# Linear attention's running sums as TensorE products in both token groups, its output summed token-major in one PSUM bank, and a new order of the work

**Profiler page.** How to read it: one execution, slowest core, us unless ns; L and a number is a source line. 1 busy time by engine, 2 the same in 40 slices (tenths; PEclk the granted TensorE clock), 3 DMA queues, 4 the chain that set the end, 5 groups by cost and what they waited for, 6 DMA issues and landing times.

```text
span 351.5 us, 4738 instructions; the slowest of 8 cores (343.3 to 351.5 us)
## 1 busy us (share of the span) xinstructions
PE 326.0 (93%) x1390; PEld 229.2 (65%) x1390; DVE 237.8 (68%) x648; ACT 145.3 (41%) x349; POOL 166.5 (47%) x177
## 2 busy tenths in 40 slices
PE   6989769569999999999999999999999999999990
PEld 6637524146666756688888765668888876676650
DVE  1469998946888745867554668685756546798444
ACT  3420311261253322657776452254766644243210
POOL 0001696761136653549535773364645535039721
PEclk9569989856999999999999999999999999999997
DMA  7921123331421210212000000543100000036600
GB/s 155 365 81 33 30 60 91 101 93 31 132 109 69 84 61 30 62 30 60 3 0 2 31 17 7 176 156 106 44 0 3 1 2 0 0 114 201 204 0 30
DMA packets 13133, 24.36 MB, mean 69 GB/s; under 512 B 2020, under 2 KB 3428, under 8 KB 12852
## 3 DMA queue, kind: packets, MB, share of 16 engines
q1 hardware_dynamic: 13108, 24.07, 21.9%
HBM read 23.37 MB, written 0.69 MB: 68 GB/s over the span
## 4 chain that ended last, share of the span: by engine, by line
PE 78%; DVE 13%; issue 4%; DMA 2%; ACT 1%; DVEq 1%; POOL 0%; SPq 0%; ACTq 0%; POOLq 0%
PE bank L676 16%; PE bank L289 12%; PE bank L291 12%; PE bank L290 12%; PE bank L629 4%; PE bank L593 4%; PE bank L617 3%; PE bank L592 2%; PE bank L631 2%; DMA wl_raw<-in_w_l 2%; PE bank L534 1%; DVE scratch L1065 1%; DVE scratch L1139 1%; DVE scratch L1101 1%; PE bank L414 1%
## 5 line engine op out<-in xcount | busy, mean ns | idle before, releaser
L1328 POOL TENSOR_TENSOR hid<-hid,row_w 128x512 f32<-128x512 f32 x63 | 80.9, 1291 | 54.2 <-DVE hid L1253 53.9
L873 ACT ACTIVATE hid<-bank 128x512 f32<-128x512 f32 x74 | 44.3, 599 | 86.5 <-PE bank L291 82.5
L289 PE MATMUL bank<-x_hi,ffn_hi 128*128 128x512 f32 x148 | 78.5, 530 | 0.5 <-DVE hid L1255 0.3
L1247 DVE SCALAR_TENSOR_TENSOR hid<-hid,bank 128x512 f32<-128x512 f32 x74 | 50.6, 684 | 35.3 <-ACT hid L873 35.2
L676 PE MATMUL bank<-hid,ffn_dn 128*128 128x512 f32 x148 | 73.4, 594 | 0.0
L291 PE MATMUL bank<-x_hi,ffn_lo 128*128 128x512 f32 x148 | 58.3, 394 | 0.0
L290 PE MATMUL bank<-x_lo,ffn_hi 128*128 128x512 f32 x148 | 58.0, 392 | 0.0
L1335 POOL TENSOR_TENSOR ffn_lo<-raw,ffn_hi 128x512 fp32r<-128x512 f32 (+1 forms) x19 | 27.8, 1464 | 54.8 <-ACT ffn_hi L884 54.8
L1253 DVE TENSOR_TENSOR hid<-bank,hid 128x512 f32<-128x512 f32 x64 | 44.2, 690 | 11.4 <-PE bank L291 9.8
L1316 POOL TENSOR_TENSOR scratch<-scratch 128x128 f32<-128x128 f32 x64 | 30.9, 506 | 25.6 <-DVE scratch L1229 25.6
L289 PEld LDWEIGHTS bank<-x_hi,ffn_hi 128*128 128x128 f32 x148 | 27.9, 188 | 17.7 <-issue 8.8
(11 more groups left out here) (194 smaller groups left out, 542.0 us busy)
## 6 DMA issues: line engine op xcount, KB each, us to landing
row_w<-cw_dram SPq DMA_DIRECT2D x64, 128.0 KB, 3.0
raw<-in_w_ffn SPq DMA_DIRECT2D x18, 256.0 KB, 2.6
row_w<-cw_dram SPq DMA_DIRECT2D x16, 256.0 KB, 3.5
ffn_dn<-in_w_dn SPq DMA_DIRECT2D x1, 1280.0 KB, 10.5
raw<-in_w_l SPq DMA_DIRECT2D x3, 384.0 KB, 3.3
ffn_dn<-in_w_dn SPq DMA_DIRECT2D x1, 1088.0 KB, 12.9
late_sb<-in_late SPq DMA_DIRECT2D x1, 952.0 KB, 7.3
resid<-in_xT SPq DMA_DIRECT2D x2, 256.0 KB, 6.2
```

Of the source, the lines that this page charges most:

```text
L289: nc.tensor.matmul(out_, w_hi, m_hi, start=start, stop=False)
L873: nc.scalar.activation(hid[:, n % HELD, :], f_bank(n, 0)[:], ACT.Tanh, scale=0.5).then_inc(th_ready, 1)
L1247: nc.vector.scalar_tensor_tensor(out=h, in0=h, scalar=1.0, in1=f_bank(n, 0)[:], op0=ALU.add, op1=ALU.mult).then_inc(s_ready, 1)
L1328: nc.gpsimd.tensor_tensor(h, h, row_w[:, row, :], ALU.mult).then_inc(w_ready, 1)
```

**Old kernel.**

- time, median of 3: 352.94 us (352.66 to 353.36)
- the profiled execution: its own time: 353.29 us
- its span, slowest core (core 4): 351.5 us
- spans of the 8 cores: 343.3 to 351.5 us
- mean granted TensorE clock of the cores: 0.945 to 0.969
- TensorE busy (matmul): 326.0 us, 93% of the span
- VectorE busy: 237.8 us, 68%
- GpSimd busy: 166.5 us, 47%
- ScalarE busy: 145.3 us, 41%
- share of the chain that ended last: PE 78%, VectorE 13%, issue 4%

**Computes.**

```
sq, sk = elu(q) + 1, elu(k) + 1                     # q, k, v = x @ w.T, heads of 8
out_m  = einsum('bhsd,mhde->mbhse', sq, memories)   # 4 memories
rel    = einsum('bhsd,mhd->mbhs', sq, memory_norms)
mem_out = sum over m of out_m / clip(rel) * softmax_m(mean_s rel)
kv_cum = cumsum(einsum('bhsd,bhse->bhsde', sk, v), axis=s)
k_cum  = cumsum(sk, axis=s)
num, den = einsum('bhsd,bhsde->bhse', sq, kv_cum), einsum('bhsd,bhsd->bhs', sq, k_cum)
out = g * mem_out + (1 - g) * num / clip(den)
x   = layernorm(x + out @ w_o.T)
```

**Modification.**

- The scans go: both groups run the same code, in which TensorE sums token-major products with the triangular matrix. Group 1's products lie in the buffer of the experts' row weights (`row_w`), whose first load waits until they are summed. VectorE multiplies all sums by the queries; GpSimd's eight multiplications go (`BY_POOL` is empty, so the new copy thread has no step).
- The memories are multiplied by the output projection once (`mw_sb`). Residual, four memory terms and the local term are then added by TensorE, token-major, in one bank, from which the layer norm reads. Two VectorE additions and the transposes of the first attention go.
- 20 instead of 13 products of zeros stand ahead, and 2 more in the order.
- The first weights are loaded from ScalarE's queue; the second group's input, the constants and the down weights wait until the first two loads have landed.
- All orders are written anew. The order of GpSimd and of SyncE changes too, and is left out here, as are the new names of semaphores.

```diff
 BATCH_E = 4
-WARM = 13
+BY_POOL = ((), ())
+WARM, FILLERS = 20, 60
...
 PE_ORDER = (
-    "AAAAaaBBBABAAAaAxABAABbxBBBbxyxxBxxxbxxxxxyyyxyyxyyyyFyFFxFyFFyFFEEFFFEFyFFyFEFEFFEEyFFFEFFFFEFFFFEF"
-    "FFFEFEFEFEFFEFEEFEEFEFFFCFFEFFFEFCFFFEECCCFFCCCCFFCCFCFCcCFCcCuCCucCCcuCCcCCcuCCucCCucCCucCucCCucCuc"
-    "CuFcCucuFcuFuFFcEuFEuFFEFEFFEuFEuFEFEFEFEEEuFFFEFEEFEFFFFDFFEEFFFFDEFFFEDDDFFDDDDFFDDFDDFDDdFDDvdDDv"
-    "dDDvdDDvdDDvdDDvdDFvdDDvdDFvdDDvdDFvdDEvdDFvdFEvdFFvdEvFFvEFFEFFEEvEEvFFFFFFEEEEvFFFNFFFFEFFFFFFEFFE"
-    "FEFEFEFEFEFEFFEFEFEFEFEFEEEN"
+    "wwAAAAaAAAAAaAaAAxMxBBBxxBxxxxxxxBxbBxBBbByBxBBxFFyFFbxFFFEEFFFEEFFFyFFEFFFFEFFFFEEEFFFFyFFyyyyyyyyF"
...
 DVE_ORDER = (
-    "AAgAAAAqAmaABAAAaBABBmBmamamamaaaBmBmmBBBbaBxbxxbxbBxbxbBxbxbbyyyyxxyxFyFFFyFyFFFFFFFyFyFFyFFFFFFFFF"
-    "FFFFFFFFFFFFFFFFFCFFCFFFFFFFCFFFCCCFFFCFCuFCFuCFCuCuCCCuuCCCuuCCCuCCuuCCCuuCCuuFCFuFFuFFuFFFFFFuuFuF"
...
+    "AAgAAAAqAAmAAmAmAamamBmamaaammaaaBBBxxrBnBxBBxBBBxnbnbxnnbnnxnnxFxFFFbbFbFFbFbFFbFFFyFFFFFFFFFFFFFyF"
+    "FFyyyFyFFFFyFFFyFFyFFCFFFCFFFFFFFCFFCFCCFFFCFCuCFFCuCuFCCCuCuuCCuCFuCCuCFuCCuCFuCCuCuCuCuFFuFFuFFFFF"
...
+        kv_tok = [[r[:, b * HELD // 2:(b + 1) * HELD // 2, :].rearrange("p r c -> p (r c)")
+                   .rearrange("p (t i c) -> p t i c", t=TILES, i=BATCH_E) for b in range(2)] for r in (hid, row_w)]
...
+                    if n == 0:
+                        sp.wait_ge(tok_cum[1], L0_D + 1)
...
+            sp.wait_ge(x_loaded[0], 16)
+            sp.wait_ge(wl0_loaded, 16)
+            sp.dma_start(resid[:, cols(1)], xT[:, cols(1)]).then_inc(x_loaded[1], 16)
             sp.dma_start(late_sb[:], late).then_inc(late_loaded, 16)
             sp.dma_start(bias0_sb[:], bias0.partition_broadcast(P)).then_inc(late_loaded, 16)
...
-            def a0_first():
-                b0, b1, b2, _ = A0_BANKS[0]
-                pe.wait_ge(wl0_split, 1)
-                pe.wait_ge(lo_ready[0], 1)
-                pe.wait_ge(set_up, 4)
+            def a0_first(g):
+                b0, b1, b2, _ = A0_BANKS[g]
+                if g == 0:
+                    pe.wait_ge(wl0_split, 1)
+                    pe.wait_ge(set_up, 4)
+                pe.wait_ge(lo_ready[g], 1)
...
+                        pe.wait_ge(tok_prod[g], TILES * ((i - 1) // BATCH_E + 1))
                     if i == 1:
-                        pe.wait_ge(sq_ready[0], 1)
-                    if i == 2:
-                        pe.wait_ge(qk_ready[0], 1)
-                    if i > 2:
-                        pe.wait_ge(qkv_ready[0], i - 2)
+                        pe.wait_ge(sq_ready[g], 1)
+                    if i > 1:
+                        cum_taken(pe, g, i - 3)
                     where = (bank[7], b0)[i % 2]
                     for q in range(SEQS):
                         o = q * SEQ
-                        one, two = (sk[:, 0, t * P:(t + 1) * P] if i == 0 else kv_tok[:, t, i - 1, :]
+                        one, two = (sk[:, g, t * P:(t + 1) * P] if i == 0
+                                    else kv_tok[g][(i - 1) // BATCH_E][:, t, (i - 1) % BATCH_E, :]
                                     for t in (SEQS * q, SEQS * q + 1))
                         nc.tensor.matmul(where[:, o:o + SEQ], one, cumsum, start=(q == 0), stop=False, skip_group_check=True)
...
-            def a0_projections(g):
-                b0, b1, b2, b3 = A0_BANKS[g]
-                xh, xl = x_hi[:, cols(g)], x_lo[:, cols(g)]
-                pe.wait_ge(lo_ready[g], 1)
-                for k, (where, ready) in ((1, (b0, k_ready)), (0, (b1, q_ready))):
-                    three_pass(where[:], wl0_hi[:, k, :], wl0_lo[:, k, :], xh, xl, stop=False)
-                    nc.tensor.matmul(where[:], ones[:], ones[:].unsqueeze(1).broadcast_to([1, TILES, P]), start=False,
-                                     stop=True).then_inc(ready, 1)
-                    yield
-                pe.wait_ge(wv_wide, 2)
-                for e in range(L0_D):
-                    if e == 1:
-                        pe.wait_ge(sk_ready[g], 1)
-                    if e >= 2:
-                        pe.wait_ge(kv_ready, e - 1)
-                    v_hi_, v_lo_ = (w[:, E_ORDER[e], :, :].rearrange("p d h -> p (d h)") for w in (wv_hi, wv_lo))
-                    three_pass((b2, b0)[e % 2][:], v_hi_, v_lo_, xh, xl).then_inc(v_ready, 1)
-                    yield
+                    last.then_inc(tok_cum[g], 1)
+                    yield
+
+            def memories_out():
+
+                pe.wait_ge(late_loaded, 32)
+                for m in range(MEMS):
+                    last = nc.tensor.matmul(bank[4][:, m * P:(m + 1) * P], mem_sb[:, m, :], wo0, start=(m == 0),
+                                            stop=(m == MEMS - 1), skip_group_check=True)
+                last.then_inc(mw_psum, 1)
+                yield
 
...
-                for m in range(MEMS + 1):
+
+                def spread_factor(m):
                     if m >= 2:
                         pe.wait_ge(qm_ready, MEMS * g + m - 1)
                     one_hot = spread[:, m * P:(m + 1) * P]
                     nc.tensor.matmul((b2, b3)[m % 2][:], one_hot, fac_hi, start=True, stop=False)
                     nc.tensor.matmul((b2, b3)[m % 2][:], one_hot, fac_lo, start=False, stop=True).then_inc(spread_ready, 1)
-                    yield
-                pe.wait_ge(qkv_ready[g], L0_D)
+
+                def by_tokens(lhs, rhs, first=False, last=False):
+
+                    for t in range(TILES):
+                        c = slice(t * P, (t + 1) * P)
+                        mm = nc.tensor.matmul(b0[:, c], lhs[:, c], rhs, start=first and t == 0, stop=last and t == TILES - 1,
+                                              skip_group_check=True)
+                    return mm
+
+                spread_factor(0)
+                yield
+                spread_factor(1)
+                yield
+                products_ready(pe, g, L0_D)
+                by_tokens(resid[:, cols(g)], ident, first=True)
+                yield
+                if g == 0:
+                    pe.wait_ge(mw_ready, 1)
                 for m in range(MEMS):
                     pe.wait_ge(qm_ready, MEMS * g + m + 1)
-                    nc.tensor.matmul(b0[:], mem_sb[:, m, :], qm[:, m, :], start=(m == 0), stop=(m == MEMS - 1))\
-                        .then_inc(mem_done, 1)
-                    yield
-                pe.wait_ge(o_ready, g + 1)
-                nc.tensor.matmul(b2[:], wo0, qm[:, 1, :], start=True, stop=True).then_inc(wo_ready, 1)
-                yield
-                norm_tokens(NORM_A0[g], b3)
+                    by_tokens(qm[:, m, :], mw_sb[:, m, :]).then_inc(mem_done, 1)
+                    yield
+                    if m + 2 <= MEMS:
+                        spread_factor(m + 2)
+                        yield
+                pe.wait_ge(local_ready, 2 * g + 2)
+                by_tokens(y_sb, wo0, last=True).then_inc(tok_ready, 1)
                 yield
                 norm_features(NORM_A0[g], b3)
...
+            def fillers():
+                for _ in range(FILLERS):
+                    nc.tensor.matmul(bank[7][:, 0:P], z_sb[:, 0, :], z_sb[:, 0, :], start=True, stop=True)
+                    yield
...
-                act.wait_ge(mem_done, MEMS * g + 1)
-                nc.scalar.activation(qm[:, 0, :], b1[:], ACT.Copy).then_inc(local_ready, 1)
-                yield
-                norm_normalise(NORM_A0[g], b3)
+                if g:
+                    act.wait_ge(tok_ready, g)
+                nc.scalar.activation(y_sb[:], b1[:], ACT.Copy).then_inc(local_ready, 1)
...
+            act.dma_start(wl0_raw[:], w_l0).then_inc(wl0_loaded, 16)
...
-                nc.vector.tensor_tensor_scan(cumk, reset, sk[:, g, :], 0.0, ALU.mult, ALU.add).then_inc(cumk_ready, 1)
-                yield
-                dve.wait_ge(cumk_ready, 1)
+
+            def a0_first_sums(g):
+                b0 = A0_BANKS[g][0]
+                dve.wait_ge(tok_cum[g], 1)
                 dve.wait_ge(sq_ready[g], 1)
-                nc.vector.tensor_tensor(cumk, cumk, sq[:, g, :], ALU.mult).then_inc(qk_ready[g], 1)
-                yield
-                for e in range(L0_D):
-                    v = kvq[:, e, :]
-                    dve.wait_ge(v_ready, e + 1)
-                    dve.wait_ge(num_done, e // BATCH_E + 1)
-                    nc.vector.tensor_tensor(v, (b2, b0)[e % 2][:], sk[:, g, :], ALU.mult).then_inc(kv_ready, 1)
-                    dve.wait_ge(kv_ready, e + 1)
-                    nc.vector.tensor_tensor_scan(v, reset, v, 0.0, ALU.mult, ALU.add).then_inc(cum_ready, 1)
-                    yield
+                if g:
+                    dve.wait_ge(den_ready, 1)
+                nc.vector.tensor_tensor(cumk, bank[7][:], sq[:, g, :], ALU.mult).then_inc(qk_ready[g], 1)
+                yield
+                for k in range(L0_D):
+                    if k not in BY_POOL[g]:
+                        dve.wait_ge(tok_cum[g], k + 2)
```

(139 more changed lines are left out.)

142 lines of the change are left out of this document (44 added, 98 removed).

**Effect.** Faster: a run takes 5.2% less time than it did.

The changed kernel took 334.5 us (median of 4 runs, 334.29 to 335.4); its time is 0.9477 of that of the kernel before (95% interval 0.9446 to 0.9508), so 18.5 us are gone. The profiled execution took 334.46 us, with a span of 332.6 us on its slowest core.

What follows compares the result with a forecast made beforehand. The prediction took VectorE to be the limit ahead of the first expert product. Experts 30 us earlier, minus 12 us of group 1's work moved behind, minus 4 us, gave 353 - 14 = 339 us, range 331 to 348 us.

Steps and rivals of the forecast that it cites:

- VectorE is the limit in the stretch ahead of the first expert product: Before the first expert product at 85.15 us: VectorE's scans and multiplications come almost without idle time ahead of them.
- VectorE is relieved by about 11 us: On VectorE: eight scans (12.1 us), a ninth and four additions go, eight multiplications (5.3 us) come; about 11 us less.
- TensorE pays about 8 us: On TensorE: sums replace value passes; with premultiplied memories and residual, about 8 us more work, some in former gaps.
- The first expert product at 52 to 56 us, 30 us earlier, by VectorE's 39 us of work and some gaps: Start of experts: VectorE's 39 us of work from about 9 us on, with gaps, put it about 30 us earlier.
- 12 us of group 1's TensorE work then lie behind it: After the first expert product: about 12 us of group 1's TensorE work, formerly ahead, fill the expert stage.
- 4 us off for VectorE in the first expert tiles and for the low clock in gaps of group 0: First expert tiles and group 0: 4 us deducted for VectorE serving both and the clock staying lower in gaps.
- The rival: Whole kernel: 8 us extra TensorE work in full, gaps and low clock remain, about 359 us; slower by over 0.2%: 0.07.

**Why the prediction held.**

The prediction was 339 us with a range of 331 to 348 us; 334.5 us were measured. Its direction, its place (the first 85 us) and its main mechanism held: VectorE relieved, and experts in what were gaps. Three of its terms were mis-sized, one of them against the other two, and it named the wrong engine for the start of the experts, so that the number came out close is in part luck.

**The main cause.** In the kernel before, TensorE could not be kept busy ahead of the expert layers: on the slowest core it stood still for 16.9 of the first 85 us, and its granted clock had a mean of 0.84 over the first 110 us. In the kernel after it stands for 2.5 us, at 1.00. Two things together did it. VectorE was relieved of the scans: with nine scans put back into the new kernel, as work that nobody reads, the time went from 334.5 to 345.44 us, and leaving them out of the old kernel (both runs with the longer row of zeros) took 9.3 us off by the ratios, 7.4 us in raw times. And the experts now run beside group 1's attention: with the same code, but the expert steps moved behind it, the time was 361.16 us, 26.7 us more and above the kernel before. The two are not to be added: they work on the same gaps, and experts called earlier in the old code, scans and all, brought nothing in the one order tried (356.38 us). A third part, about 3 us, is the longer row of zeros at the start: it took 3 us off the kernel before, and its absence cost the kernel after 2.8 us.

**The accounting.** Over the first 110 us of the slowest core, TensorE's busy time rose from 93.12 to 107.53 us, 14.4 us of gaps closed, and its mean clock from 0.84 to 1.00. As an estimate, each window's busy time multiplied by its clock, 79.0 us of full-clock work became 107.5 us, 28.5 us more: half of it gaps, half of it the clock, which fell behind the gaps. About 7.4 us of it are the additional sums and products (an estimate from the busy times ahead of the first expert product and behind it), and 2.3 us additional zeros:

```profile
1.06 5.68 PE L690 MATMUL bank<-z_sb 128*128 128x128 f32 x26 [1.06 <-DVE minus_one L1280]
...
1.05 7.40 PE L720 MATMUL bank<-z_sb 128*128 128x128 f32 x40 [1.05 <-DVE minus_one L1269]
8.29 0.61 PE L715 MATMUL bank<-z_sb 128*128 128x128 f32 x4
```

(the first line is the kernel before). That leaves 18.8 us; the span fell by 18.9 us. The two halves are not prices: from 10 to 25 us the low clock (0.55) cost 6.4 us of full-clock work, yet bridging the gap ahead of it in the old kernel won only 3 us, because TensorE then waited longer for VectorE.

**Step by step.**
- "VectorE is the limit in the stretch ahead of the first expert product": held in part. In the old kernel it was busy for 40.4 of the 42 us from 25 to 67 us (19.81 and 20.58 us), and nine scans of 1.5 us each put back into the new kernel cost 10.9 us. But in the last 18 us ahead of the first expert product, from which the prediction started, VectorE was busy for only 11.73 us. There TensorE waited for a chain of short steps that goes from engine to engine (its longest wait, 2.86 us, ended with the low part of group 1's factors), and then did what was due at half the clock. The old kernel without the scans shows it too: from 45 to 67 us TensorE still stood for 8.3 us beside a VectorE at 15.69 of 22 us, and its longest wait, 4.05 us, was for one of GpSimd's multiplications.
- "VectorE is relieved by about 11 us": held for the operations that were counted, 11.6 us by the groups of both kernels, but VectorE's busy time fell by more, from 237.8 to 221.6 us, 16.2 us. The other 4.6 us are operations that stayed and became shorter: the subtraction for the low part of the factors (80x512) took 1,608 ns on average before and 690 ns after, that for the low part of the layer input (128x512) 1,090 and 866 ns. That the scan is the dear operation is in the rows: 1,507 ns on average for 128x512 beside 668 ns for a multiplication of the same shape. The average holds time lost beside GpSimd; the shortest scans took 1.23 us, 1.84 times the multiplication. The Trainium skill, page "DVE: opcode table, instruction layouts, handler registers and perf-mode slots", section "6. Datapath and trigger behaviour", says that the built-in scan runs at half throughput, since its result has to go back to an earlier stage; the 1.84 times of the trace are close to that.
- "TensorE pays about 8 us": held, with 7.4 us by the estimate above. A half step of sums stays at 0.65 us.
- "The first expert product at 52 to 56 us, 30 us earlier, by VectorE's 39 us of work and some gaps": too early, and by the wrong engine. It came at 58.47 us, 26.7 us earlier. VectorE had 39.10 us of work up to there, as counted, and so stood still for a third of the time. TensorE was busy for 56.00 of the 58.47 us, and its only wait from 16 us on was one of 0.40 us. What set the start was TensorE's own work in its order, which the prediction did not add up; that the two came within 3 to 6 us of each other is luck.
- "12 us of group 1's TensorE work then lie behind it": held as a count, about 12 us, but wrong as a term of the sum. The kernel before also had about 4 us of group 1's work behind its first expert product (memory terms, output product, transposes and routing, from 86 to 102 us). The stretch from the first expert product to the end grew from 266.4 to 274.1 us, by 7.8 us.
- "4 us off for VectorE in the first expert tiles and for the low clock in gaps of group 0": wrong. Up to 58.47 us no window is below the full clock, and from 58.47 us to 110 us TensorE has no gap worth naming and the full clock, since VectorE, at 15.56 of 18 us from 67 to 85 us, keeps up.

The sum as it should have been is 26.7 minus 7.8, 18.9 us; the prediction had 30 minus 12 minus 4, 14 us. The late start was the one error to the other side, and it hid part of the other two.

**The rival.** The slower outcome (gaps stay, the clock falls as long, 8 us of work come in full) gave 359 us. It did not occur, but it is close to what the new code does when its experts don't overlap: 361.16 us. Some 2 us of that come from the way in which the steps were moved. The new code is the dearer one for TensorE, and in this order it lost to the old; how far another order without overlap would come is not shown.

**What stays open.** The separate worth of the token-major output with the residual, which saves four VectorE additions and the transposes, was not measured; nor was an order tuned for the old code. One untuned order with early experts left the old code at 1.0036 of its time. GpSimd lost eight multiplications of group 1 (1,555 ns on average), and the first loads and the row weights were issued otherwise; no run prices either by itself. By the traces the first real product came at 8.66 instead of 8.81 us, so the loads cannot have brought much there.

**What to carry to other kernels.**

Where one engine is full and another has gaps, look for a form of the work that costs the idle engine more and the full one less: here some 7 us more on TensorE bought 11 us and more on VectorE, and the order then filled the rest. When work moves past a marker such as the first expert product, count what already stood behind it in the old kernel, or the same work is charged twice. To say when a stage will be reached, add up the work of every engine ahead of it, above all of the one that the change gives more to do. A gap of TensorE has to be looked at together with the clock behind it, which here took as much full-clock work as the gaps did; what comes back when a gap is closed depends on whether another engine is waiting to be the limit.

**What the runs showed of the hardware.**

- Two levels of TensorE's clock show in the duration of one form, a float32 product in one pass of 256 columns: 0.28 us at a granted clock of 1.00 and 0.41 us at 0.5 (1.2 instead of 2.4 GHz). On core 7 of the new kernel with 13 zeros the fall came about a microsecond after work had been taken up again: TensorE stood for 1.82 us, restarted at 8.42 us, and the products became longer from 9.30 us on. On core 2 of the same execution, after 2.43 us, the very first product was long:

```profile
8.51 0.55 PE L450 MATMUL bank<-wl_hi,x_hi 128*128 128x256 f32 x1 [2.43 <-DVE x_lo L950]
```

- The length of that gap alone doesn't tell whether the clock falls. In the kernel before, cores that had stood for 1.13 us or less kept it, and those with 1.45, 2.08 and 2.21 us lost it. In the new kernel with 13 zeros a core with 1.81 us lost it (mean clock 0.976, span 335.4 us), while one with 2.37 us kept it (0.993, 332.8 us).
- The first weights land at different times on the cores of one run: in the kernel before the load of `wl_raw` took 3.3 us on core 1 and 5.7 us on cores 4 and 7, and the first real product started between 6.36 and 8.81 us. With the same program the spans then differed by 8.2 us, most of it from the clock and not from the 2.5 us of the start.
- VectorE and GpSimd lengthen each other's operations where both work in SBUF alone. In the kernel before (core 4), a scan that began 0.12 us into an operation of GpSimd took 2.23 us, one that began ahead of GpSimd's took 1.23 us, and GpSimd's operation, 1.28 us by itself, took 2.21 and 1.99 us when a scan was under way. A multiplication of VectorE with one operand in PSUM that ran beside GpSimd at 43.25 us took 0.68 us, as elsewhere. Start and duration:

```profile
26.93 1.28 POOL L1335 TENSOR_TENSOR ffn_lo<-raw,ffn_hi 128x512 fp32r<-128x512 f32 x1 [26.48 <-ACT ffn_hi L884]
27.05 2.23 DVE L1089 TENSOR_TENSOR_SCAN scratch<-late_sb,scratch 128x512 f32<-128x512 f32 x1
...
43.96 1.57 DVE L1101 TENSOR_TENSOR_SCAN scratch<-late_sb,scratch 128x512 f32<-128x512 f32 x1
44.40 2.21 POOL L1335 TENSOR_TENSOR ffn_lo<-raw,ffn_hi 128x512 fp32r<-128x512 f32 x1
...
61.12 1.23 DVE L1101 TENSOR_TENSOR_SCAN scratch<-late_sb,scratch 128x512 f32<-128x512 f32 x1
61.42 1.99 POOL L1335 TENSOR_TENSOR ffn_lo<-raw,ffn_hi 128x512 fp32r<-128x512 f32 x1 [2.16 <-ACT ffn_hi L884]
```
